# Ranking the edges of a cell by six classes of tiles instead of by a running prefix over 36 tiles

## The diff under test

Window tile t = 6 m + c has turn m and class c. TensorE no longer carries a prefix over six chunks of six tiles. The marks of tiles whose numbers are equal modulo six are summed: VectorE adds turns 0 to 2 to turns 3 to 5 (`classes`), and TensorE adds the three halves that are left while it counts, in one group of 19 matmuls per block instead of six groups with 37. The count for an edge is over all marks in lower classes and over those of its own class in lower partitions; one row of six counts is used by all six turns. What is left, edges of one class in the same partition in an earlier turn, is found by comparing an edge's code with the codes 6, 12, 18, 24 and 30 tiles before (`own`, `apart`: five more bf16 columns of `hits` per edge, for which `rank` takes off 5). `code_pad` holds 30 columns of -1 ahead of the codes. The group of TensorE stands at q == 2 of a round, where chunks had stood at q = 0, 1, 2 and 3. ScalarE copies the counts once per block, not six times. Ahead of the loop `hit(0)` comes after two `lows`, not after fourteen.

```diff
 WIN = 36
-CHUNK = 6
-CHUNKS = WIN // CHUNK
+CLASSES = 6
+TURNS = WIN // CLASSES
+HALF = TURNS // 2
+BACK = TURNS - 1
+CG = CLASSES // 2
 THIRD = WIN // 3
-assert CHUNKS * CHUNK == WIN and CHUNK % 2 == 0 and THIRD % 2 == 0 and (CHUNK + 2) * NB <= 512
+assert CLASSES * TURNS == WIN and CLASSES % 2 == 0 and TURNS % 2 == 0 and THIRD % 2 == 0 and CLASSES * NB <= 512
...
         assert SLOTS * JT * D + 3 * more_cols <= 4 * hot_cols + 3 * third_cols
-        hits = graph_buf(WIN * SC // 2, BF16).rearrange("p (g s t) -> p g s t", g=WIN // 2, t=2)
+        hits = graph_buf(WIN * (SC + BACK) // 2, BF16).rearrange("p (g s t) -> p g s t", g=WIN // 2, t=2)
         window_sums = graph_buf(WIN).rearrange("p (g t) -> p g t", t=2)
-        window_codes = graph_buf(WIN // 2, BF16)
         window_ranks = graph_buf(WIN // 2, BF16)
...
         marks_buf = fixed_buf(WIN * SC // 2, BF16).rearrange("p (g s t) -> p g s t", g=WIN // 2, t=2)
-        pair_marks = fixed_buf(WIN // 2 * SC // 2, BF16).rearrange("p (g s) -> p g s", g=WIN // 2)
+        class_marks = fixed_buf(WIN // 2 * SC // 2, BF16).rearrange("p (m c s t) -> p m c s t", m=HALF, c=CG, t=2)
...
         iota_i = sb("iota_i", [P, P], I32)
+        code_pad = sb("code_pad", [P, BACK * CLASSES + WIN], BF16)
+        window_codes = code_pad[:, BACK * CLASSES:]
+        own_codes = sb("own_codes", [P, WIN], BF16)
...
-        near_cols = CHUNKS * (CHUNK + 2) * SC // 2
-        near = tiles2[:, 0:near_cols].bitcast(BF16).rearrange("p (c g s t) -> p c g s t", c=CHUNKS, g=CHUNK // 2 + 1, t=2)
+        near_cols = CLASSES * SC // 2
+        near = tiles2[:, 0:near_cols].bitcast(BF16).rearrange("p (c s t) -> p c s t", c=CG, t=2)
...
-            def keep_prefix(b, c, first=False):
-
-                gate(act, prefix_made, CHUNKS * b + (c + 1))
-                if c == 0 and not first:
+            def keep_prefix(b, first=False):
+
+                gate(act, prefix_made, b + 1)
+                if not first:
                     gate(act, hits_made, b)
-                nc.scalar.activation(near[:, c, :, 0:NB].rearrange("p g s t -> p g t s"), psPrefix.rearrange("p (g t) s -> p g t s", t=2),
+                nc.scalar.activation(near[:, :, 0:NB].rearrange("p c s t -> p c t s"), psPrefix.rearrange("p (c t) s -> p c t s", t=2),
                                      ACT.Relu).then_inc(prefix_kept, 1)
             def keep_slots(b, par, first=False):
...
             highs(0, 2)
-            for c in range(CHUNKS):
-                keep_prefix(0, c, first=True)
-                highs(2 + 2 * c, 2)
-            highs(14, 8)
+            keep_prefix(0, first=True)
+            highs(2, 20)
             keep_slots(0, 0, first=True)
-            for c in range(CHUNKS):
-                highs(22 + 4 * c, 4)
-                keep_prefix(1, c)
-            highs(46, NBLK - 46)
+            highs(22, 12)
+            keep_prefix(1)
+            highs(34, NBLK - 34)
...
                         keep_product(d - 1, 1 - dr, stores)
-                    if bucket and q < 4:
-                        for c in ((0,), (1,), (2, 3), (4, 5))[q]:
-                            keep_prefix(d + 2, c)
+                    if bucket and q == 2:
+                        keep_prefix(d + 2)
...
-            def prefix(b, c, first=False):
-
-
-                if c == 0:
-                    pe.wait_ge(marks_made, b + 1)
-                if not (first and c == 0):
-                    pe.wait_ge(prefix_kept, CHUNKS * b + c)
-                g = c * (CHUNK // 2)
-                reach = CHUNK + 1 if c < CHUNKS - 1 else CHUNK
-                nc.tensor.matmul(psPrefix[:, 0:CHUNK].rearrange("p (g t) s -> p g t s", t=2), less_upper[:],
-                                 marks_buf[:, g:g + CHUNK // 2, 0:NB].rearrange("p g s t -> p g t s"), start=True, stop=True, skip_group_check=True)
-                if c == 0:
-                    for t in reversed(range(reach - 1)):
-                        nc.tensor.matmul(psPrefix[:, t + 1:reach], less_ones[:],
-                                         marks_buf[:, g + t // 2, 0:NB, t % 2].unsqueeze(1).to_broadcast([P, reach - 1 - t, NB]),
+            def prefix(b, first=False):
+
+                pe.wait_ge(classes_made, b + 1)
+                if not first:
+                    pe.wait_ge(prefix_kept, b)
+                for m in range(HALF):
+                    nc.tensor.matmul(psPrefix.rearrange("p (c t) s -> p c t s", t=2), less_upper[:],
+                                     class_marks[:, m, :, 0:NB].rearrange("p c s t -> p c t s"), start=m == 0, stop=True, skip_group_check=True)
+                for c in reversed(range(CLASSES - 1)):
+                    for m in range(HALF):
+                        nc.tensor.matmul(psPrefix[:, c + 1:], less_ones[:],
+                                         class_marks[:, m, c // 2, 0:NB, c % 2].unsqueeze(1).to_broadcast([P, CLASSES - 1 - c, NB]),
                                          start=False, stop=True, skip_group_check=True)
-                else:
-
-                    if c == 1:
-                        pe.wait_ge(pairs_made, b + 1)
-                    for q in reversed(range((reach - 1) // 2)):
-                        nc.tensor.matmul(psPrefix[:, 2 * q + 2:reach], less_ones[:],
-                                         pair_marks[:, g + q, 0:NB].unsqueeze(1).to_broadcast([P, reach - 2 - 2 * q, NB]),
-                                         start=False, stop=True, skip_group_check=True)
-                    nc.tensor.matmul(psPrefix[:, 0:CHUNK].rearrange("p (g t) s -> p g t s", t=2)[:, :, 1], less_ones[:],
-                                     marks_buf[:, g:g + CHUNK // 2, 0:NB, 0], start=False, stop=True, skip_group_check=True)
-                carried = cap_row[:, 0:NB] if c == 0 else near[0:1, c - 1, CHUNK // 2, 0:NB, 0]
-                nc.tensor.matmul(psPrefix[:, 0:reach], ones_b[0:1, :], carried.unsqueeze(1).to_broadcast([1, reach, NB]),
+                nc.tensor.matmul(psPrefix, ones_b[0:1, :], cap_row[:, 0:NB].unsqueeze(1).to_broadcast([1, CLASSES, NB]),
                                  start=False, stop=True, skip_group_check=True).then_inc(prefix_made, 1)
             def to_slots(b, j, first=False):
...
                         to_slots(d + 1, q - 1)
-                    if bucket and q in (2, 3):
-                        prefix(d + 2, 2 * q - 2)
+                    if bucket and q == 2:
+                        prefix(d + 2)
...
                         agg_times(d - 1, 1 - dr)
-                    if bucket and q < 4:
-                        prefix(d + 2, (0, 1, 3, 5)[q])
-
-            for c in range(CHUNKS):
-                prefix(0, c, first=True)
+
+            prefix(0, first=True)
             pe.wait_ge(tops_made, 1)
             nc.tensor.transpose(psTop, left_col[:], ident[:]).then_inc(tops_turned, 1)
             for j in range(3):
                 to_slots(0, j, first=True)
-            for c in range(CHUNKS):
-                prefix(1, c)
+            prefix(1)
             pe.wait_ge(product_out, 2 + NBLK)
...
             v.memset(cap_row[:], float(P))
-            v.memset(psPrefix, 0.0)
+            v.memset(code_pad[:, 0:BACK * CLASSES], -1.0)
...
             def marks(b):
-                gate(dve, codes_made, b + 1)
+                gate(dve, codes_made, 2 * b + 1)
                 v.tensor_tensor(marks_buf, in_pairs(window_codes, SC), number_pairs(WIN // 2, SC), ALU.is_equal).then_inc(marks_made, 1)
-            def pairs(b):
+            def own(b):
+
+                v.tensor_scalar(own_codes[:], window_codes, 0.5, NB + 0.5, ALU.max, ALU.min).then_inc(codes_made, 1)
+
+            def classes(b):
                 gate(dve, marks_made, b + 1)
-                v.tensor_tensor(pair_marks[:, CHUNK // 2:], marks_buf[:, CHUNK // 2:, :, 0], marks_buf[:, CHUNK // 2:, :, 1], ALU.add).then_inc(pairs_made, 1)
+                by_turn = marks_buf.rearrange("p (m c) s t -> p m c s t", m=TURNS)
+                v.tensor_tensor(class_marks, by_turn[:, 0:HALF], by_turn[:, HALF:], ALU.add).then_inc(classes_made, 1)
+
+            def apart(b):
+
+                gate(dve, codes_made, 2 * b + 2)
+                pad = code_pad[:]
+                earlier = bass.AP(pad.tensor, pad.offset, [pad.ap[0], [2, WIN // 2], [CLASSES, BACK], [1, 2]])
+                here = own_codes[:].rearrange("p (g t) -> p g t", t=2).unsqueeze(2).to_broadcast([P, WIN // 2, BACK, 2])
+                v.tensor_tensor(hits[:, :, 0:BACK], here, earlier, ALU.not_equal)
             def ends(b, window):
...
             def hit(b):
-                gate(dve, prefix_kept, CHUNKS * b + CHUNKS)
-                by_chunk = "p (c g) s t -> p c g (s t)"
-                v.tensor_tensor(hits.rearrange(by_chunk, c=CHUNKS), near[:, :, 0:CHUNK // 2].rearrange("p c g s t -> p c g (s t)"),
-                                marks_buf.rearrange(by_chunk, c=CHUNKS), ALU.mult).then_inc(hits_made, 1)
+                gate(dve, prefix_kept, b + 1)
```

(33 more changed lines are left out.)

## What the kernel has to compute

```python
def conv(z, W, b):
    h = z @ W
    msg = h[src] * norm[:, None]                    # norm = dis[src] * dis[dst]
    return segment_sum(msg, dst, num_segments=n) + b
z = relu(conv(layernorm(x), W1, b1))
z = conv(z, W2, b2)
x = x + z / max(norm(z), 1e-12)
x = x + experts(layernorm(x))                       # top 2 of 8 experts, hidden width 682
```

## Where the time went without the edit

| what | value |
|---|---|
| median of three runs | 2825.36 us |
| the profiled execution | 2826.54 us, its span 2824.7 us |
| mean granted TensorE clock | 0.98 of full speed (2.4 GHz) |
| PE busy, whole span | 2635.0 us (93%) |
| DVE busy, whole span | 1645.1 us (58%) |
| ACT busy, whole span | 954.7 us (34%) |
| 500 to 900 us, in the loop of layer 1: PE, DVE, ACT busy | 390.66, 326.40, 214.29 of 400 us |
| 100 to 280 us, ahead of that loop: PE, DVE, ACT busy | 130.83, 163.36, 93.52 of 180 us |

### Profiler output for the unedited kernel

The page is one execution under the profiler, slowest core; times in us unless marked ns, Lnnn a source line. Parts: engine busy times, 40 slices in busy tenths (PEclk is TensorE's granted clock), DMA queues, the critical chain, the costliest instruction groups (busy, mean ns, idle before and its releaser), DMA issues.

```text
span 2824.7 us, 68295 instructions
## 1 busy us (share of the span) xinstructions
PE 2635.0 (93%) x21969; PEld 2150.3 (76%) x21970; DVE 1645.1 (58%) x3489; ACT 954.7 (34%) x1869; POOL 263.6 (9%) x210
## 2 busy tenths in 40 slices
PE   2884999999999999999999999994999999999998
PEld 2882788777877778777889888883777777777776
DVE  8997788888888788876233333342333333333333
ACT  1554555555555555554011111111222222222221
POOL 0000000000000000000001221032111111111111
PEclk9996999999999999999999999997999999999999
DMA  3000222222222222222677777773221212211211
GB/s 124 0 0 10 77 79 83 80 77 77 82 80 78 78 81 82 79 77 88 201 200 229 229 229 216 213 221 109 34 32 30 34 31 32 34 31 31 34 32 23
DMA packets 188128, 251.17 MB, mean 89 GB/s; under 512 B 25236, under 2 KB 184195, under 8 KB 187575
## 3 DMA queue, kind: packets, MB, share of 16 engines
q1 hardware_dynamic: 160096, 216.84, 24.4%
q0 software_dynamic: 20352, 26.26, 5.4%
q10 hardware_dynamic: 7596, 6.94, 0.7%
HBM read 131.14 MB, written 119.46 MB: 89 GB/s over the span
## 4 chain that ended last, share of the span: by engine, by line
PE 67%; DVE 18%; issue 10%; DVEq 2%; ACT 1%; DMA 1%; SPq 0%; POOLq 0%; ACTq 0%
PE ps L1149 24%; PE ps L1333 17%; PE ps L1350 10%; DVE late L1624 5%; PE ps L1119 3%; PE ps L1342 2%; DVE hid L1576 2%; PE ps L1131 2%; DVE late L1582 2%; DVE late L1611 2%; PE ps L1166 2%; PE ps L1109 1%; DVE w L1493 1%; PE ps L1103 1%; DVE late L1588 1%
## 5 line engine op out<-in xcount | busy, mean ns | idle before, releaser
L1149 PE MATMUL ps<-w 128*128 128x256 f16 x4802 | 581.9, 273 | 9.5 <-issue 9.5
L1149 PE MATMUL ps<-acc,w 128*128 128x256 f16 x4802 | 542.1, 273 | 5.2 <-DMA w<-cells 5.2
L1149 PEld LDWEIGHTS ps<-acc,w 128*128 128x128 f16 x4802 | 470.4, 99 | 59.2 <-issue 5.6
L1333 PE MATMUL ps<-w,tiles 128*128 x1696 | 508.1, 452 | 2.9 <-DVE hid L2033 2.3
L1149 PEld LDWEIGHTS ps<-w 128*128 128x128 f16 x4802 | 451.3, 98 | 73.6 <-issue 21.6
L1333 PEld LDWEIGHTS ps<-w,tiles 128*128 128x128 f32 x1696 | 322.2, 190 | 156.4 <-issue 5.9
L1624 DVE TENSOR_TENSOR late<-late,w 128x1792 bf16<-128x1792 bf16 (+1 forms) x392 | 377.1, 984 | 15.5 <-issue 7.2
L871 ACT CAST w<-ps 128x896 f16<-128x896 f32 x343 | 309.9, 904 | 170.8 <-PE ps L1131 164.7
L2033 DVE TENSOR_TENSOR hid<-hid,ps 128x684 f32<-128x684 f32 x106 | 91.9, 867 | 320.5 <-PE ps L1342 294.1
L833 ACT ACTIVATE tiles<-ps 128x392 bf16<-128x392 f32 x294 | 186.4, 634 | 263.7 <-PE ps L1109 263.7
L747 POOL DMA_INDIRECT expert_lists<-late,pos_i x98 | 97.9, 999 | 1826.9 <-DVE pos_i L1975 1799.1
(11 more groups left out here) (252 smaller groups left out, 3141.2 us busy)
## 6 DMA issues: line engine op xcount, KB each, us to landing
cells<-w SPq DMA_DIRECT2D x343, 224.0 KB, 1.9
w<-cells SPq DMA_DIRECT2D x343, 224.0 KB, 3.3
tiles<-expert_lists SPq DMA_DIRECT2D x106, 130.0 KB, 2.1
w<-rest_rows SPq DMA_DIRECT2D x49, 128.0 KB, 2.9
acc<-in_x SPq DMA_DIRECT2D x1, 6144.0 KB
late<-in_x SPq DMA_DIRECT2D x48, 128.0 KB, 2.4
out_rows<-late ACTq DMA_DIRECT2D x48, 128.0 KB, 3.1
w<-in_w SPq DMA_DIRECT2D x23, 237.0 KB
```

Of the source, the lines that this page charges most:

```text
L1149: mm = nc.tensor.matmul(psSum[dr], cells[q][:, c], of[:, part, q * CELLS + c], start=q == 0 and c == 0 and part == 0, stop=q == BATCHES - ...
L1333: mm = nc.tensor.matmul(ps[:, 2 * a + c, 0:HH], xT[:, r, k], w13[:, a, k, bass.ds(e * HP + c * HH, HH)], start=k == 0, stop=k == KC - 1)
```

## Measured

The kernel now needs 1.2% more time.

The kernel after takes 2860.28 us (median of four runs, 2854.15 to 2861.55), the kernel before 2824.27 us beside it. The ratio is 1.0122 with a 95% interval of 1.0104 to 1.0139: 1.2% slower, where 0.4% faster was forecast. The profiled execution of after has a span of 2859.7 us, 35.0 us above before's.

The account below looks back on a forecast made before the run. VectorE and TensorE in turn were taken to bound layer 1's loop, VectorE the part before it. -0.1 us per block, -5 us over 47 blocks, and -6 us before the loop gave -11 us: 2815 us, range 2802 to 2834.

Parts of the forecast that it names:

- Ahead of the loop: Before layer 1's loop, where VectorE is the bound: -1.8 us, -5 us and +1 us for small additions, -6 us together.
- the ring: In layer 1's loop VectorE and TensorE in turn set the pace, neither alone; period 21.6 us, change -0.1 us per block.
- VectorE's part: Loop, from `values` to the first `slot_hots`: `window_sum` adds 0.2 us and `own` 0.1 us per block.
- bring nothing: Loop: the other three prefix chunks lie where TensorE would only wait longer for VectorE, so removing them gains nothing.
- TensorE's part of the ring: Loop, first to last `to_slots`: three chunks out, 2.25 us, new group in, 1.8 us; -0.4 us per block.
- The fill of a buffer: Before the loop, on VectorE: the fill shrinks from 2400 columns to 300, -1.8 us.
- VectorE's waits of about 1.2 us for ScalarE: Before the loop: the waits before `lows`, one per chunk, mostly go, -5 us.
- The total: Whole kernel: -5 us over 47 blocks and -6 us before the loop, -11 us, hence 2815 us; chance of faster 0.57.
- The way to the other side: VectorE's additions cost 0.5 us, the new group as much as three chunks: 2843 us; chance of slower 0.19.

## Looking back

### Why the prediction was wrong

**The main cause: the clock of TensorE, which the sum left out.** VectorE and TensorE take turns in each round of the loop (one block); call that the ring. The forecast held that the matmuls taken out of VectorE's part of it "bring nothing", since TensorE would only wait longer. That step failed: they brought a loss, because the longer wait was followed by a lower clock. TensorE's pauses per block grew from 0.5 us to 2.35 and 0.74 us, with only 0.6 us of work between them, and in 32 of 48 rounds the granted clock then fell to 1.2 GHz, at which 14 matmuls took 2.91 us and not 1.70. The middle rounds that were hit took 22.9 to 23.5 us, the others 21.4 to 21.9 us. With nothing added but 24 matmuls per round that nobody reads, in the pause, the clock stayed up in all but two rounds and the kernel took 2813.12 us, 47 us less, by its trace 49.0 us less in the loop. The rounds of the change that were not hit took the same time in both kernels, within 0.03 us.

Taking matmuls out of the kernel before, at places where TensorE would wait anyhow, made that one slower as well, 2840.37 against 2827.14 us. Its 38 rounds at full clock kept their times within 0.02 us, so at full clock such matmuls do "bring nothing", as forecast; the ten rounds with a slow stretch made the loss. What the table of the kernel before had shown was a granted clock of 0.85 from 100 to 280 us, where TensorE was busy for 130.83 of 180 us, against 1.00 in the loop, where it hardly paused.

The Trainium skill, "TensorE: Matmul & The Clock Gate", section "HAM oscillation — how this bites in real kernels", tells of a kernel that falls to the lower clock anew in each turn of its loop because TensorE waits there. This trace agrees in kind, with a wait for VectorE in place of one for a transfer: mean clock 0.95 from 500 to 900 us where it was 1.00 before. Not every turn was hit here, but 32 of 48.

**The ring: right.** The forecast was that only what lies in an engine's own part of the ring counts. (Its period of 21.6 us, 800 us over 37 waits, was a little short: a round of the kernel before took 21.89 us. The sum doesn't use it.) With the group of matmuls moved one place later, out of TensorE's part, a round fell from 21.65 to 19.86 us, by 1.8 us, and the group itself takes 1.78 us. The kernel then took 2721.0 us, against 2813.12 us with the group in its place and the pause filled.

**TensorE's part of the ring: right within 0.1 us.** Three chunks of 0.75 us out and 1.8 us in were to give -0.4 us. The new group takes 1.78 us. A round at full clock is 0.23 us shorter than before with VectorE's additions in it (21.65 against 21.89 us), so TensorE's part gave about 0.5 us.

**VectorE's part: right.** Forecast +0.3 us; with these additions left out a round was 0.26 us shorter. The reduction over 1080 instead of 900 elements took 1.28 us and not 1.09. The Trainium skill, "VectorE: DVE Perf Modes", section "The perf-mode tier table", says that a reduction has only the slowest of the rates; the trace agrees, with 187 ns for 180 elements more, 1.04 ns each, where an elementwise product of 1800 bf16 elements (`hit`) took 1084 ns, 0.60 ns each.

**Ahead of the loop: right in direction, a little small.** Forecast -6 us; the first `take_sums` (the once-per-block operation that bounds the rounds) came 8.6 us earlier. The fill of a buffer gave 1.75 us, and nearly all of VectorE's waits of about 1.2 us for ScalarE there went.

**The total.** At full clock the parts come out near the forecast: the loop of the kernel with the filled pause takes 1030.5 us against 1038.5, which is -8.0 us where -5 was forecast, and the part ahead is -7.0 us where -6 was. That its 2813.12 us lie so close to the forecast 2815 is partly luck: a middle round gained 0.23 us and not 0.1, and against that stand two rounds with a slow stretch and 4.9 us more behind the loop, where the forecast had no change. The change as made adds the lower clock's 49.0 us in the loop. The way to the other side that was named, dearer additions on VectorE and a dearer new group, was not the one that came; the range of 2802 to 2834 us had no room for the clock.

### What to carry to other kernels

Work of TensorE that is off the critical path still isn't free to remove: its pauses can lower the clock at which the critical matmuls behind them run. When TensorE and VectorE take turns in a loop, ask for each operation in whose turn it lies; one group of matmuls moved by one place, into the turn in which TensorE waits, was worth 1.8 us of a round of 21.65 us and filled the pause too. Before forecasting a gain from taking work out, add up the idle time that TensorE will have in one go, and look for rows in the trace where it had such idle time and what its clock did after it.

### What the runs showed of the hardware

- The clock fell after pauses of 2.1 to 2.6 us followed, after 0.6 us of work, by one of 0.74 us; not in each round but in 32 of 48. In the kernel before with work cut out, three pauses per round (0.57 or 1.05, 0.74 and 0.72 us) were followed by a lower clock in 10 of 48 rounds; with two of 0.56 and 0.74 us on average (the group moved later) the clock stood at 1.00 in all rounds but the first.
- Of rounds with the same 208 matmuls, those with a stretch at the lower clock were 1.4 to 1.7 us longer than the same round with the pause filled (one: 1.0 us). Which round is hit isn't told by its own instructions, and no run here settled it.
- A mean granted clock of 0.95 looks harmless. It stood for 49.0 us in a loop of 1079.5 us: the slow stretch came each time right after TensorE had been released, in its own part of the ring, and VectorE's wait at the end of that part grew from 3.1 us with the pause filled to 3.9 us.
